# Denominators spread by a block matrix and inverted as exp(-ln) on ScalarE, in place of a reciprocal on VectorE and a broadcast product

## The diff under test

Each sequence's key sums now fill a 128 x 128 block matrix per pair of heads, so that one matmul per channel block gives the denominators already spread over the rows of both heads. One such matmul stands behind each k unit. ScalarE inverts each as exp(-ln(den + 1e-6)) between the relus of k; VectorE squares the relu (max(k,0) times relu) and multiplies q by the bf16 inverse from SBUF. Banks 6 and 7 go by a list, and the tile that folds the second sequence's M alternates denominators and folds in it. In the first tile the k mixes are made during q and the r mixes during k. NKF goes from 5 to 4.

```diff
-NKF = 5
+NKF = 4
+def banks67(S, NT):
+    order = []
+    for ti in range(S * NT):
+        fold = ti % NT == 0 and ti > 0
+        for j in range(8):
+            if fold:
+                order.append(("M", ti // NT, j))
+        if ti == 0:
+            order.append(("ks", S - 1))
+        for j in range(8):
+            order.append(("den", ti, j))
+            if fold:
+                order.append(("M", ti // NT, 8 + j))
+    return order
...
@@ TensorE @@
+        def den(ti, c):
+            b = bank67("den", ti, c)
+            e.wait_ge(vQF, 8 * ti + c + 1)
...
+            e.matmul(PS[b][:, :], km[ti // NT][:, c, :], qm[:, c, 0:512], start=True, stop=True
+                     ).then_inc(pDEN, 1)
...
-                if j == 4:
...
-                    for c in range(NCH):
-                        m = e.matmul(PS[b][0:16, :], km[s][:, c * 16:(c + 1) * 16], qm[:, c, 0:512],
-                                     start=(c == 0), stop=(c == NCH - 1))
...
                 m.then_inc(pKF, 1)
+                den(ti, j)
                 if second:
-                    fold(8 + j, bank67((vM, 8 + j + 1)))
+                    fold(8 + j, bank67("M", s, 8 + j))
...
                 if kind == "vf" and j == 0:
-                    e.wait_ge(aKA, 8 * (ti + 1))
+                    e.wait_ge(vKA, 8 * (ti + 1))
...
-                    for c in (nbc, nbc + 1):
-                        b = bank67((vQN, 8 * ti + c + 1))
-                        e.matmul(PS[b][:, :], bcm_sb[:, c, 0:128], recb, start=True, stop=True
-                                 ).then_inc(pBC, 1)
...
@@ VectorE @@
-            e.tensor_scalar(recf, b[0:16, :], 1e-6, None, ALU.add).then_inc(vEPS, 1)
-            e.reciprocal(recf, recf).then_inc(vRC, 1)
-            e.tensor_copy(recb, recf).then_inc(vREC, 1)
...
+            def qn(c):
+                e.wait_ge(aRB, 8 * ti + c + 1)
+                e.tensor_tensor(qm[:, c, 0:512], qm[:, c, 0:512], rb[c % 2], ALU.mult).then_inc(vQN, 1)
+            def kact(j):
...
+                e.scalar_tensor_tensor(k_act[:, j, 0:512], PS[(NU * ti + 8 + j) % NR][:, :], 0.0, rl[j % 2],
+                                       ALU.max, ALU.mult).then_inc(vKA, 1)
...
+            for j in range(8):
+                kact(j)
+                if second:
+                    folded(8 + j)
+                if j >= 2:
+                    qn(j - 2)
+                if ti == 0:
+                    if j < 7:
+                        dif(0, j + 1)
+                    mix_r(0, j, 8 + j)
...
@@ ScalarE @@
+        def recip(ti, c):
...
+            e.activation(lnd[c % 2], PS[b][:, :], AF.Ln, bias=epsden).then_inc(aLD, 1)
+            e.wait_ge(aLD, n + 1)
...
+            e.activation(rb[c % 2], lnd[c % 2], AF.Exp, scale=-1.0).then_inc(aRB, 1)
...
                 e.activation(rl[j % 2], PS[(NU * ti + 8 + j) % NR][:, :], AF.Relu).then_inc(aRL, 1)
-                e.activation(k_act[:, j, 0:512], rl[j % 2], AF.Square).then_inc(aKA, 1)
+                if j > 0:
+                    recip(ti, j - 1)
+            recip(ti, 7)
```

More of the change, by code:

```diff
@@ L42, in build @@
     muk_h = nc.dram_tensor("muk", [128, NCH], F32, kind="ExternalInput").ap()
-    bcm_h = nc.dram_tensor("bcm", [16, NCH, 128], BF16, kind="ExternalInput").ap()
     ident_h = nc.dram_tensor("ident", [128, 128], BF16, kind="ExternalInput").ap()
@@ L62, in build @@
     kvT = sb("kvT", [128, NCH, 128], BF16)
-    km = [sb("km%d" % s, [128, NCH * 16], BF16) for s in range(S)]
-    bcm_sb = sb("bcm_sb", [16, NCH, 128], BF16)
+    km = [sb("km%d" % s, [128, NCH, 128], BF16) for s in range(S)]
     identsb = sb("identsb", [128, 128], BF16)
@@ L68, in build @@
     epsln = sb("epsln", [128, 1], F32)
+    epsden = sb("epsden", [128, 1], F32)
     ones = sb("ones", [128, 1], F32)
@@ L83, in build @@
     v_tm = [sb("v_tm%d" % i, [128, C], BF16) for i in range(2)]
-    assert cur[0] <= SBUF_HI - 4128
+    assert cur[0] <= SBUF_HI - 4128, cur[0] - SBUF_HI + 4128
     cur[0] = SBUF_HI - 4128
@@ L93, in build @@
     rl = [sb("rl%d" % i, [128, 512], F32) for i in range(2)]
-    th = [sb("th%d" % i, [128, 512], F32) for i in range(2)]
+    th = rl
+    lnd = [sb("lnd%d" % i, [128, 512], F32) for i in range(2)]
+    rb = [sb("rb%d" % i, [128, 512], BF16) for i in range(2)]
     u = [sb("u%d" % i, [128, 512], F32) for i in range(3)]
-    recf = sb("recf", [16, 512], F32)
-    recb = sb("recb", [16, 512], BF16)
     yt = [sb("yt%d" % i, [128, C], F32) for i in range(2)]
@@ L115, in build @@
     pT, pK, pV, pKV, pKS, pM = (sem(n) for n in ("pT", "pK", "pV", "pKV", "pKS", "pM"))
-    pQ, pKF, pDEN, pBC, pR, pVF, pAT = (sem(n) for n in ("pQ", "pKF", "pDEN", "pBC", "pR", "pVF", "pAT"))
+    pQ, pKF, pDEN, pR, pVF, pAT = (sem(n) for n in ("pQ", "pKF", "pDEN", "pR", "pVF", "pAT"))
     vMS, vBS, vBN, vNMR, vXF, vKF, vV, vEXT, vKM = (
         sem(n) for n in ("vMS", "vBS", "vBN", "vNMR", "vXF", "vKF", "vV", "vEXT", "vKM"))
-    vEDGE, vDIF, vMIX, vQF, vEPS, vRC, vREC, vQN, vU, vY, vM = (
-        sem(n) for n in ("vEDGE", "vDIF", "vMIX", "vQF", "vEPS", "vRC", "vREC", "vQN", "vU", "vY", "vM"))
+    vEDGE, vDIF, vXK, vXR, vQF, vKA, vQN, vU, vY, vM = (
+        sem(n) for n in ("vEDGE", "vDIF", "vXK", "vXR", "vQF", "vKA", "vQN", "vU", "vY", "vM"))
     aLN, aRS, aXN, aNR, aKE, aM = (sem(n) for n in ("aLN", "aRS", "aXN", "aNR", "aKE", "aM"))
-    aQR, aQE, aRL, aKA, aTH = (sem(n) for n in ("aQR", "aQE", "aRL", "aKA", "aTH"))
+    aQR, aQE, aRL, aLD, aRB, aTH = (sem(n) for n in ("aQR", "aQE", "aRL", "aLD", "aRB", "aTH"))
     gXB, gKS = sem("gXB"), sem("gKS")
+    ORDER67 = banks67(S, NT)
+    AT67 = {u: i for i, u in enumerate(ORDER67)}
     def bank_k(gg):
@@ L152, in sync_prog @@
         load_x(4)
-        e.dma_start(bcm_sb, bcm_h).then_inc(dMU, 16)
         e.dma_start(mur_sb, mur_h).then_inc(dMU, 16)
@@ L201, in kv, with ksum @@
             m.then_inc(pKV, 1)
-        def ksum(s):
+        def ksum(s, bank):
             e.wait_ge(gKS, NG * (s + 1))
             for pr in range(NCH):
-                m = e.matmul(PS[6][:, pr:pr + 1], ks[:, pr * 128:(pr + 1) * 128], ones,
+                m = e.matmul(PS[bank][:, pr:pr + 1], ks[:, pr * 128:(pr + 1) * 128], ones,
                              start=(pr == 0), stop=(pr == NCH - 1))
@@ L271, in pe_prog @@
             if gg == NG + 1:
-                ksum(0)
+                ksum(0, 6)
             if NG + 2 <= gg < NG + 10:
@@ L279, in pe_prog, with bank67 @@
         kv(NGG - 1)
[L282 to L291, removed]
+        def bank67(*unit):
+            i = AT67[unit]
+            if i < 2:
+                e.wait_ge(aM, 16)
+            else:
+                kind, t0, j0 = ORDER67[i - 2] if ORDER67[i - 2][0] != "ks" else ("ks", 0, 0)
+                if kind == "ks":
+                    e.wait_ge(vKM, S)
+                elif kind == "den":
+                    e.wait_ge(aLD, 8 * t0 + j0 + 1)
+                else:
+                    e.wait_ge(vM, 16 * (t0 - 1) + j0 + 1)
+            return 6 + i % 2
+        def den(ti, c):
+            b = bank67("den", ti, c)
+            e.wait_ge(vQF, 8 * ti + c + 1)
+            if c == 0 and ti % NT == 0:
+                e.wait_ge(vKM, ti // NT + 1)
+            e.matmul(PS[b][:, :], km[ti // NT][:, c, :], qm[:, c, 0:512], start=True, stop=True
+                     ).then_inc(pDEN, 1)
         def bank(ti, kind, j):
@@ L299, in bank @@
                 t0, (k0, j0) = (n - NR) // NU, UNITS[(n - NR) % NU]
-                e.wait_ge({"q": vQF, "kf": aRL, "r": aTH, "vf": vU, "at": vY}[k0], 8 * t0 + j0 + 1)
+                e.wait_ge({"q": vQF, "kf": vKA, "r": aTH, "vf": vU, "at": vY}[k0], 8 * t0 + j0 + 1)
             return PS[n % NR]
@@ L316, in pe_prog @@
                 if second:
-                    fold(j, bank67((vM, j + 1)))
+                    fold(j, bank67("M", s, j))
             if ti == 0:
-                bank67((vKM, S))
-                ksum(S - 1)
-            e.wait_ge(vMIX, 8 * (ti + 1))
+                ksum(S - 1, bank67("ks", S - 1))
             for j in range(8):
-                if j == 4:
[L324 to L329, removed]
-                    for c in range(NCH):
-                        m = e.matmul(PS[b][0:16, :], km[s][:, c * 16:(c + 1) * 16], qm[:, c, 0:512],
-                                     start=(c == 0), stop=(c == NCH - 1))
-                    m.then_inc(pDEN, 1)
+                if j == 0:
+                    e.wait_ge(vXK, 8 * (ti + 1))
                 b = bank(ti, "kf", j)
@@ L338, in pe_prog @@
                 m.then_inc(pKF, 1)
+                den(ti, j)
                 if second:
-                    fold(8 + j, bank67((vM, 8 + j + 1)))
-            nbc = 0
+                    fold(8 + j, bank67("M", s, 8 + j))
             for kind, j in UNITS[16:]:
                 lo, h = (j // 2) * 128, j % 2
+                if kind == "r" and j == 0:
+                    e.wait_ge(vXR, 8 * (ti + 1))
                 if kind == "vf" and j == 0:
```

(110 more changed lines are left out.)

## What the kernel has to compute

```
xn = layernorm(x)                              # x: 16 x 4096 x 1024, 16 heads of 64
qf, kf = elu(xn @ wq.T) + 1, elu(xn @ wk.T) + 1
den = sum_d(qf * sum_t kf) + 1e-6              # one number per row and head
att = (qf @ (kf.T @ v)) / den @ wo.T + bo
xk, xr = mu_k * xn + (1 - mu_k) * prev(xn), the same with mu_r
ffn = sigmoid(xr @ W_r) * (relu(xk @ W_k)**2 @ W_v)
y = x + att + ffn
```

## Baseline

| | before |
|---|---|
| time of the profiled execution | 1781.79 us |
| its span (slowest core) | 1780.2 us |
| PE busy | 1703.9 us (96%) |
| DVE busy | 969.9 us (54%) |
| ACT busy | 660.4 us (37%) |
| mean granted TensorE clock, by core | 0.991 to 0.993 |
| PE waiting for qm, before at | 28.9 us in 16 waits |
| PE waiting for xk, before k | 7.7 us in 1 wait |

### Its profile

One profiled execution on the slowest core, in us unless ns is written; L12 is line 12 of the kernel. 1 busy time (PEld: TensorE's weight loads), 2 busy tenths in 40 slices (PEclk: granted clock), 3 DMA queues, 4 the chain that ended last, 5 costly groups with the idle time before them and its releaser, 6 DMA issues.

```text
span 1780.2 us, 25435 instructions; the slowest of 8 cores (1773.7 to 1780.2 us)
## 1 busy us (share of the span) xinstructions
PE 1703.9 (96%) x8512; PEld 779.8 (44%) x8512; DVE 969.9 (54%) x1569; ACT 660.4 (37%) x1107; POOL 394.5 (22%) x289
## 2 busy tenths in 40 slices
PE   4999999999998999999999999999999999999997
PEld 2455555555553444344444444444444443444443
DVE  3555556565656556455564645566455564645552
ACT  3454554655543241432404224141432414234140
POOL 3676665766660000000000000000000000000000
PEclk9999999999998999999999999999999999999999
DMA  9588883545431213131231312213132131312113
GB/s 194 175 220 214 256 228 129 198 159 181 158 131 48 48 24 66 29 48 40 32 60 36 48 36 36 50 22 65 31 48 43 29 60 36 48 36 36 24 24 47
DMA packets 51246, 151.13 MB, mean 85 GB/s; under 512 B 4256, under 2 KB 20640, under 8 KB 50480
## 3 DMA queue, kind: packets, MB, share of 16 engines
q0 software_dynamic: 24656, 98.58, 24.9%
q1 hardware_dynamic: 26464, 50.94, 9.5%
HBM read 80.29 MB, written 83.89 MB: 92 GB/s over the span
## 4 chain that ended last, share of the span: by engine, by line
PE 92%; DMA 3%; DVE 2%; issue 1%; ACT 1%; POOL 0%; SPq 0%; DVEq 0%; ACTq 0%; POOLq 0%
PE B L354 38%; PE B L182 22%; PE B L336 13%; PE B L313 12%; DMA x_tm<-x 3%; PE B L362 2%; PE B L331 2%; PE B L198 1%; PE B L175 1%; DVE qm L558 1%; PE B L190 1%; DMA y<-x_tm 0%; PE B L211 0%; DVE xk L502 0%; ACT rT L621 0%
## 5 line engine op out<-in xcount | busy, mean ns | idle before, releaser
L728 POOL DMA_DIRECT2D y<-yt x64 | 54.3, 849 | 1177.6 <-DVE yt L577 1112.0
L690 ACT ACTIVATE th<-B 128x512 f32<-128x512 f32 x128 | 76.4, 597 | 569.2 <-PE B L354 569.2
L354 PE MATMUL B<-M,qm 128*128 128x512 bf16 x1024 | 242.9, 383 | 28.9 <-DVE qm L558 28.9
L354 PE MATMUL B<-WT_wr,xr 128*128 128x512 bf16 x1024 | 245.2, 383 | 0.0
L354 PE MATMUL B<-WT_wvf,k_act 128*128 128x512 bf16 x1024 | 242.2, 379 | 0.0
L336 PE MATMUL B<-xk,WT_wkf 128*128 128x512 bf16 x1024 | 230.3, 383 | 7.7 <-DVE xk L502 7.7
L182 PE MATMUL B<-WT_wv,XF 128*128 128x512 bf16 x992 | 224.2, 379 | 1.3 <-DVE v_tm L419 1.3
L313 PE MATMUL B<-XF,WT_wq 128*128 128x512 bf16 x1024 | 224.8, 379 | 0.0
L182 PE MATMUL B<-WT_wk,XF 128*128 128x512 bf16 x992 | 224.2, 379 | 0.2 <-DVE kf_tm L414 0.2
L567 DVE SCALAR_TENSOR_TENSOR u<-th,B 128x512 f32<-128x512 f32 x128 | 88.0, 687 | 220.7 <-PE B L354 220.7
L354 PEld LDWEIGHTS B<-M,qm 128*128 128x128 bf16 x1024 | 99.5, 98 | 155.0 <-issue 39.0
(11 more groups left out here) (66 smaller groups left out, 1627.1 us busy)
## 6 DMA issues: line engine op xcount, KB each, us to landing
x_tm<-x SPq DMA_DIRECT2D x64, 512.0 KB, 4.1
y<-x_tm POOLq DMA_DIRECT2D x64, 512.0 KB, 3.7
y<-yt POOLq DMA_DIRECT2D x64, 512.0 KB, 5.4
xnt<-XF POOLq DMA_DIRECT2D x16, 1024.0 KB, 6.7
XF<-xnt SPq DMA_DIRECT2D x16, 1024.0 KB, 5.5
WT_wk<-wk POOLq DMA_DIRECT2D x4, 512.0 KB, 16.4
WT_wv<-wv POOLq DMA_DIRECT2D x4, 512.0 KB, 31.6
WT_wo<-wo POOLq DMA_DIRECT2D x1, 2048.0 KB, 17.7
```

What stands on the lines that cost most here:

```text
L354: m = e.matmul(b[:, :], src[:, c, lo:lo + 128], w[:, c, h * 512:(h + 1) * 512], start=(c == 0), stop=(c == NCH - 1))
L690: e.activation(th[j % 2], PS[(NU * ti + AT[("r", j)]) % NR][:, :], AF.Tanh, scale=0.5).then_inc(aTH, 1)
L728: e.dma_start(y_h[gg // NG, (gg % NG) * 128:(gg % NG + 1) * 128, :], yt[gg % 2], accum_op=ALU.add).then_inc(dY[gg % 2], 16)
```

## A guess before measuring

The second pass was taken as bound by TensorE. Removing 6.0 us a tile, less new costs, gave net 4.7 us, 75 us in 16 tiles; less 10 us in the ninth: 1780 - 65 = 1715 us, range 1688 to 1744.

## Measured

Faster: a run takes 2.3% less time than it did.

The changed kernel takes 1738.84 us (median, 1738.42 to 1739.88) against 1780.17 us (median of four runs), a ratio of 0.9765 with a 95% interval of 0.9753 to 0.9777.

What follows compares the result with a forecast made beforehand.

Steps and rivals of the forecast that it cites:

- The broadcasts: Second pass, r units: each broadcast pair stretches r's eight matmuls to 2.36 us, 0.63 us a pair, 2.52 us a tile, removed.
- The first attention product waits 1.78 us: Start of attention in each second-pass tile: TensorE waits 1.78 us for the last divided q; the change was expected to remove it.
- The slow stretch of TensorE behind that wait: After attention's first wait: granted clock 0.67 for 5.1 us, costing 1.68 us a tile, expected to go.
- 0.7 us lost: Before ln in each tile: a 1.28 us table load, about half hidden by two banks, leaving 0.7 us lost.
- Eight single denominators at an estimated 0.3 us: In each second-pass tile: eight single denominators at an estimated 0.3 us each add 0.6 us.
- ScalarE's relu, ln and exp for a k unit: In k: ScalarE's three operations take an estimated 2.07 us a unit, against TensorE's 2.0.
- Ninth tile: Denominators and folds alternate, so each denominator waits for the ln of the one before: seven times 1.4 us, 10 us.
- First tile: The 7.7 us wait for k mixes shrinks but one for r mixes appears: nothing net.

## Looking back

### Why the prediction was right, and where its sum was off

The main cause of the outcome: TensorE, on the path in every tile, was rid of eight broadcast products and one wait per tile, and had to give about half of that back in new waits. With eight such products put back into the changed kernel it took 41.7 us more; with the wait ahead of attention taken out of the kernel before, that took 35.6 us less. Against these 77 us, ScalarE's table load ahead of ln cost 24 us (the time that the changed kernel gained with a plain copy in place of ln). The ninth tile, where denominators and folds alternate in banks 6 and 7, cost some 13 us beyond that: without the load it still took 87.45 us, against 70.81 us for an ordinary tile and 3.5 us for its 16 folds. With 3 us for denominators that are a little cheaper the terms make -43 us, for -41 measured.

**Forecast: 1715 us in 1688 to 1744, faster. Measured: 1738.84 us, ratio 0.9765 (0.9753 to 0.9777).** The direction and the mechanisms hold; the gain is 41 us where the sum had 65, and the time lies in the range, but only 5 us from its slow end.

**The broadcasts, "0.63 us a pair, 2.52 us a tile": right.** Eight such products put back into the changed kernel lengthened an ordinary tile by 2.54 us.

**"The first attention product waits 1.78 us": right, and the wait is gone.** With that wait alone taken out, the ordinary tiles of the kernel before were 1.83 us shorter.

**The slow stretch of TensorE behind that wait, "for 5.1 us more the granted clock is 0.67, costing 1.68 us": the term that was mis-sized.** It was read from one tile and multiplied by 16. The wait of 1.7 to 2.1 us is there in all 16 tiles of the kernel before, but only in four do the eight matmuls behind it take long; on the other cores it is two to four. These are six of the 16 rows of its timeline:

```profile
593.87 3.52 PE L354 MATMUL B<-M,qm 128*128 128x512 bf16 x8 [1.72 <-DVE qm L558]
...
670.89 1.89 PE L354 MATMUL B<-M,qm 128*128 128x512 bf16 x8 [1.78 <-DVE qm L558]
...
823.35 1.89 PE L354 MATMUL B<-M,qm 128*128 128x512 bf16 x8 [1.78 <-DVE qm L558]
...
1203.85 2.69 PE L354 MATMUL B<-M,qm 128*128 128x512 bf16 x8 [1.89 <-DVE qm L558]
...
1356.31 1.89 PE L354 MATMUL B<-M,qm 128*128 128x512 bf16 x8 [1.78 <-DVE qm L558]
...
1507.43 2.49 PE L354 MATMUL B<-M,qm 128*128 128x512 bf16 x8 [2.13 <-DVE qm L558]
```

The term was 16 x 1.68 = 27 us and should have been about 7: 20 of the 24 us by which the sum was too large. The tile that had been read, 77.08 us long, was one of two such among thirteen without folds; eleven took 75.38 us.

**"0.7 us lost" to the table load, of which "two banks hide about half": half of what it costs.** The third denominator comes 1.2 us late and the eighth 0.2, and with a plain copy in place of ln, and so no load, a tile was 1.41 us shorter. The place was right, ahead of the first ln, but the two banks hide none of the 1.28 us in the end. The Trainium skill, "ScalarE: Activation LUTs", under "Table sets: the hidden batching unit", puts exp with tanh in one set and ln with exp in another; this trace agrees, with 15 loads ahead of ln and 16 ahead of tanh in 16 tiles and none ahead of an exp.

**"Eight single denominators at an estimated 0.3 us": too dear.** Each costs 0.22 us, 1.73 us a tile, for about 1.9 us before. This and the load's error cancel, which is luck: without the clock term the sum gave 3.0 us an ordinary tile, and 75.38 - 72.22 = 3.16 us was measured.

**ScalarE's relu, ln and exp for a k unit, "an estimated 2.07 us" "against TensorE's 2.0": wrong, harmless.** The ln starts before the relu ahead of it has ended (by 0.10 us), the round is 1.84 us for 1.94 us of TensorE, and the lag of the load is made up within k.

**Ninth tile, where each denominator waits for the ln of the one before, "seven times 1.4 us, 10 us": the right wait, a little short.** Six waits were 1.58 to 1.85 us and the first, with the table load in it, 3.00 us, 12.8 us in all, and the granted clock fell to 0.50 for 5 us behind it. The tile became 11 us longer, not 5 (10 less the saving of a tile). With all folds moved behind the q units, k fell from 34.7 to 16.9 us, so the order is the cause, but 6 us came back in q.

**First tile, "nothing net" from the mixes: nearly right.** The wait of 7.7 us for k mixes became 2.4 us for these and 3.8 us for r mixes; with the slow matmuls behind them 10.7 us became 10.3.

### What to carry to other kernels

On a TensorE that hardly rests, a product with few rows cost no less than one with many (0.635 us for a pair with 16 rows and 512 columns, all told, and 0.22 us for a denominator with 128 rows and as many columns): fold a broadcast into the weights of the product before it. When work moves to ScalarE, count the table sets per round of the loop and look at what the first load holds up. And before a loss seen in one iteration is multiplied by their number, look at the same row in all of them.

### What the runs showed of the hardware

- A table load is 1.283 us on ScalarE's timeline, with nothing more behind it: the ln starts 0.01 us after its end. Relu's start to ln's is 0.48 us without it (717.27 to 717.75) and 1.91 us with it (713.99 to 715.90). The Trainium skill, "ScalarE: Activation LUTs", under "What ACT_TABLE_LOAD costs", has 1283 ns for the load and 1380 ns for a drain, 2.66 us in all; the load agrees, while the whole switch is 1.43 us here.
- The granted clock isn't a fixed answer to a wait. In the kernel before, TensorE waits 1.72 to 2.13 us ahead of attention in every tile; on the profiled core 4 of 16 such waits were followed by a slow stretch, which cost 1.6 to 1.7 us, and of the 13 that were 1.78 us long only one. On all eight cores it was 22 of 128, in tiles that differ from core to core. Behind the waits of 1.06 to 1.14 us in the ordinary tiles of the kernel after there was none: these tiles take 72.19 to 72.57 us on all eight cores.
- VectorE's product of q with the inverse takes 417 ns from SBUF in bf16, and took 683 ns from PSUM in f32.
